# Counting one-hot rows in two bursts of 64 instead of four of 32, in a ring of four PSUM banks

## The chip, the cores and the metric

The kernel runs on one core of one Trainium2 chip. The metric is the device time of one execution in microseconds (us), lower is better; the times given are medians of several runs. The profile is one execution, taken by the hardware profiler; its span (first to last instruction) is shorter than the device time of the same execution.

## The reference, cut to what matters

```python
B, M, N, D, C = (1024, 100, 5000, 256, 625)
bipr = jnp.zeros((b, n + 1), jnp.float32)
bipr = bipr.at[jnp.arange(b)[:, None], x].set(1.0)   # x: 1024 x 100 ids
bipr = bipr[:, :-1]
h = bipr @ W1.T + b1                                 # 1024x5000 by 5000x256
return h @ W2.T + b2                                 # 1024x256 by 256x625
```

Each of 1024 rows has 100 ids; the row's multi-hot vector of 5000 entries goes through two linear layers in float32.

## The kernel before, in words

The 1024 rows are worked in 8 tiles of 128 rows (TILES, TILE). An id is written as high x 128 + low, with low in 0..127 (LO = 128) and high in 0..39 (HI = 40). All engines run their own instruction list, and semaphores tie them; the order of work on each engine is written out by hand.

**Digits and one-hot rows (VectorE).** `cut` (L260) takes the ids of a tile apart into low and high in four small operations; `widen_tile` on ScalarE (L355) writes them as bf16. `one_hot(t, n)` (L278 to 294) compares them with 0, 1, 2, ...: for each row of a block a 100 x 128 matrix of low digits and a 100 x 40 matrix of high digits, two operations per block, both of L289. The blocks of a tile are rows 0 to 64, 64 to 96 and 96 to 128 (BLOCKS; tile 0 has five). `hot` holds a single tile, so a block may be written only when the counts of the same rows of the tile before are done (L284).

**Counts (TensorE).** `count(t, burst)` (L449 to 462): for each row one matmul multiplies the low one-hot matrix (as weights) by the high one-hot matrix, 100x128 by 100x40, which gives how often each of 128 x 40 ids occurs in the row. A burst is 32 rows, in three steps of 11, 11 and 10 rows; each step fills one PSUM bank of a ring (`counts`, COUNT_SLOTS = 3). Before a step TensorE waits until ScalarE has freed the bank (L457), that is, has finished the step that used it last.

**Bits (ScalarE).** `to_bits` (L371 to 381) takes each step's counts through Sign into `bits` (0.0 or 1.0, two tiles' worth).

**First layer (TensorE).** `first_layer(t, lo, hi)` (L468): for each of 40 values of the high digit one matmul of 128x128 bits by 128x512 weights (high and low part of W1 side by side, `w_parts`) into `acc`, one bank for even tiles and one for odd. Tiles 1 to 6 leave the last value of the high digit to GpSimd (`sum_left`, `add_left`, L233 to 251), which gets those eight columns of bits turned by a DMA out to DRAM and back on SyncE's queue (`turn_left_bits`, L173). So a steady tile has 39 such matmuls. Tile 0 is done chunk by chunk as W1 arrives and is split in parts (`first_tile`, L484; `split_high` on ScalarE, L366 to 369; `split_low` on GpSimd, L206).

**The rest of a tile.** ScalarE copies the high half of `acc` out (`take_high`, L383), GpSimd adds the left terms, VectorE adds the low half (`add_halves`, L304); TensorE transposes (`transpose_h`, L502); ScalarE adds b1 (`take_hT`, L390); TensorE multiplies by W2 into `fin` (`second_layer`, L518, 512 + 113 columns in two banks, all in fp32); VectorE adds b2 (`finish`, L307); SyncE stores.

**The order of TensorE in a steady tile** sets everything around the change. While the first layer of tile t+1 runs, the counts of tile t+2 are put in between. HI_BEFORE = [19, 26, 30, 34] says after how many matmuls of the first layer each burst comes (L546 to 556):

```python
for n, before in enumerate(HI_BEFORE):
    first_layer(t + 1, done, before)
    done = before
    if n == 1:
        second_layer(t)
    count(t + 2, n)
    if n == 0:
        transpose_h(t)
first_layer(t + 1, done, HI)
```

VectorE's order is: block 0 of tile t+2, `add_halves(t)`, `cut` of tile t+3, blocks 1 and 2 of tile t+2, `finish(t)` (L328 to 343). ScalarE's is: `take_high(t)`, bits of burst 0, `take_hT(t)`, bits of burst 1, `widen_tile(t+3)`, bits of bursts 2 and 3 (L434 to 442). In the start-up TensorE fills its waits with `keep_warm` matmuls (L464) on the identity matrix, 8 between the bursts of tile 0. The eight PSUM banks are all taken: counts 3, digits 1, `acc` 2, `fin` 2.

Of the kernel before, what the change touches and what calls it, by code (L numbers as in the profile page):

```python
# [5 lines left out]
P = 128  # L6
# [4 lines left out]
TILE = 128  # L11
# [10 lines left out]
COUNT_SLOTS = 3  # L22
STEPS = [(burst + lo, burst + hi) for burst in range(0, TILE, 32) for lo, hi in ((0, 11), (11, 22), (22, 32))]
COUNT_STEPS = len(STEPS)
BURSTS = COUNT_STEPS // COUNT_SLOTS
FIRST_BLOCKS = [(0, 32), (32, 64), (64, 96), (96, 118), (118, 128)]
BLOCKS = [(0, 64), (64, 96), (96, 128)]
# [11 lines left out]
HI_BEFORE = [19, 26, 30, 34]  # L39
WARM_UP = 14  # L40
KEEP_WARM = 8

assert len(HI_BEFORE) == BURSTS and TILES % 2 == 0
# [3 lines left out]
def blocks_of(t):  # L47
    return FIRST_BLOCKS if t == 0 else BLOCKS

# [7 lines left out]
def recommender(nc, ids, w1, b1, w2, b2, out):  # L57
# [4 lines left out]
    with ExitStack() as ctx:  # L62
# [42 lines left out]
        fin = ctx.enter_context(nc.psum_tensor("fin", [P, 2 * BANK], f32))  # L105
# [54 lines left out]
        def _(sp):  # L160
# [12 lines left out]
            def turn_left_bits(t):  # L173

                sp.wait_ge(bits_ready, (t + 1) * COUNT_STEPS)
# [83 lines left out]
        def _(dve):  # L259
# [18 lines left out]
            def one_hot(t, n):  # L278
                lo, hi = blocks_of(t)[n]
                if t > 0:  # L280
                    if n == 0:
                        dve.wait_ge(digits_ready, t)

                    dve.wait_ge(counted, (t - 1) * COUNT_STEPS + hi // 32 * COUNT_SLOTS)  # L284
# [22 lines left out]
            def finish(t):  # L307
                dve.wait_ge(fin_ready, t + 1)
                if t >= 2:
                    dve.wait_ge(y_stored[t % 2], (t // 2) * 16)  # L310
                nc.vector.tensor_tensor(y[:, t % 2, :], fin[:, 0:CLASSES], b2_s[:, :], ALU.add)\  # L311
                    .then_inc(y_ready, 1)
# [20 lines left out]
            for t in range(TILES - 1):  # L333
# [6 lines left out]
                if t + 2 < TILES:  # L340
                    one_hot(t + 2, 1)
                    one_hot(t + 2, 2)
# [10 lines left out]
        def _(act):  # L353
# [17 lines left out]
            def to_bits(t, step):  # L371
                lo, hi = STEPS[step]
                act.wait_ge(counted, t * COUNT_STEPS + step + 1)
                if step == 0 and t >= 2:
# [5 lines left out]
                    counts[:, step % COUNT_SLOTS, 0:(hi - lo) * HI].rearrange("p (b k) -> p k b", k=HI),  # L380
# [18 lines left out]
            def burst_to_bits(t, burst):  # L399
                for step in range(burst * COUNT_SLOTS, (burst + 1) * COUNT_SLOTS):  # L400
                    to_bits(t, step)
# [15 lines left out]
            split_high(3)  # L417
            burst_to_bits(0, 2)
            burst_to_bits(0, 3)
            split_high(4)  # L420
# [8 lines left out]
            widen_tile(2)  # L429
            burst_to_bits(1, 2)  # L430
            load_left(6)
            burst_to_bits(1, 3)
            act.wait_ge(small_landed, 3 * 16)
            for t in range(TILES):  # L434
                take_high(t)
                for burst in range(BURSTS):
# [4 lines left out]
                    if burst == 1 and t + 3 < TILES:  # L441
# [6 lines left out]
        def _(pe):  # L448
            def count(t, burst):  # L449
                made = 0  # L450
                for step in range(burst * COUNT_SLOTS, (burst + 1) * COUNT_SLOTS):
                    if blocks_until(t, STEPS[step][1] - 1) > made:
                        made = blocks_until(t, STEPS[step][1] - 1)
                        pe.wait_ge(hot_ready, made)
                    if t * COUNT_STEPS + step >= COUNT_SLOTS:

                        pe.wait_ge(bits_ready, t * COUNT_STEPS + step - COUNT_SLOTS + 1)  # L457
                    lo, hi = STEPS[step]
# [9 lines left out]
            def first_layer(t, lo, hi):  # L468
                half = t % 2
                if lo == 0:  # L470
                    pe.wait_ge(bits_ready, (t + 1) * COUNT_STEPS)
                    if t >= 2:
                        pe.wait_ge(h_ready, t - 1)
                end = HI - 1 if t in LEFT_TILES else HI
# [33 lines left out]
            def products(t, part, c):  # L508
                lo, hi = BANKS_OF_CLASSES[part]
                return nc.tensor.matmul(fin[:, lo:hi], hT[:, t % 2, c, :], w2_s[:, c, lo:hi],  # L510
# [18 lines left out]
            for burst in range(BURSTS):  # L529
                count(0, burst)  # L530
                if burst < BURSTS - 1:
                    keep_warm(KEEP_WARM)
            pe.wait_ge(bits_ready, COUNT_STEPS)
# [3 lines left out]
            first_tile(9)  # L537
            count(1, 1)
            first_tile(5)
            count(1, 2)  # L540
            first_tile(6)
            first_tile(7)
            count(1, 3)
# [15 lines left out]
            first_layer(t + 1, 0, HI_BEFORE[1])  # L559
# [39 lines left out]
```

## Time and profile before

| what | value |
|---|---|
| median of 3 runs | 140.08 us (139.87 to 140.44) |
| the profiled execution itself | 140.0 us |
| its span | 138.2 us |
| mean granted TensorE clock | 0.997 |
| TensorE matmuls busy | 132.4 us, 96% of the span |
| VectorE busy | 110.0 us, 80% |
| ScalarE busy | 66.9 us, 48% |
| GpSimd busy | 80.0 us, 58% |

In the profile PE is TensorE's matmuls and PEld its weight loads, which overlap them; DVE is VectorE, ACT ScalarE, POOL GpSimd, SP SyncE. The q behind an engine's name marks a record of its sequencer: a wait or the issue of a DMA. Matmul records overlap, since a matmul is shown from its start to a modelled end, so the distance between two starts, not the duration, is what one costs in a stream. A row with xN covers N instructions in a run. In the chain of waits (the chain of work that ended last, followed back from the end) each piece runs from the end of the work before it to its own end.

### The profile page before, as it was taken

How to read it: one execution, taken by the hardware profiler on the slowest of the kernel's cores; microseconds unless marked ns; L12 is line 12 of the kernel's file. 1: busy time of each engine (PE TensorE's matmuls, PEld its weight loads, DVE VectorE, ACT ScalarE, POOL GpSimd, SP SyncE). 2: the span in 40 equal slices, each digit the busy share in tenths (PEclk: the TensorE clock that was granted, in tenths of full speed). 3: DMA queues.
4: the chain of work that ended last, by engine and by line, in shares of the span. 5: the costliest groups of instructions: out<-in, count | busy, mean ns of one | idle time of the engine just before them, and what ended most of it. 6: DMA issues, size and time to landing. Idle time of an engine off the chain costs nothing.

```text
span 138.2 us, 3479 instructions
## 1 busy us (share of the span) xinstructions
PE 132.4 (96%) x1502; PEld 107.4 (78%) x1502; DVE 110.0 (80%) x100; ACT 66.9 (48%) x147; POOL 80.0 (58%) x53
## 2 busy tenths in 40 slices
PE   5999889999999999999999999999999999999990
PEld 5999878887867886878868886788687777888770
DVE  2999999999997999699988999699969994010032
ACT  4499698962419514770548151842386054811110
POOL 2699969995049979804991299324980499020000
PEclk9999999999999999999999999999999999999998
DMA  3999994344612010101002100201020100100004
GB/s 85 358 321 299 350 365 145 81 83 82 66 1 97 1 1 5 75 26 1 0 0 97 2 0 5 93 6 1 0 93 6 4 0 31 67 0 5 0 13 172
DMA packets 14811, 10.49 MB, mean 76 GB/s; under 512 B 6996, under 2 KB 13544, under 8 KB 14796
## 3 DMA queue, kind: packets, MB, share of 16 engines
q1 hardware_dynamic: 13564, 9.09, 22.5%
q10 hardware_dynamic: 1232, 1.18, 5.0%
q8 instruction: 12, 0.20, 0.6%
q14 instruction: 3, 0.02, 0.0%
HBM read 7.69 MB, written 2.58 MB: 74 GB/s over the span
## 4 chain that ended last, share of the span: by engine, by line
PE 95%; ACT 1%; DVE 1%; POOL 1%; issue 0%; POOLq 0%
PE acc L478 47%; PE counts L460 19%; PE fin L510 11%; PE fin L466 9%; PE acc L494 6%; PE acc L505 1%; PE acc L489 1%; PE counts L515 1%; ACT bits L378 1%; DVE y L349 1%; POOL ident L203 0%; POOL digit L199 0%; POOL ident L201 0%; POOLq L203 0%; POOLq L199 0%
## 5 line engine op out<-in xcount | busy, mean ns | idle before, releaser
L289 DVE TENSOR_TENSOR hot<-lows,digit_bank 100x4096 bf16<-100x4096 bf16 (+3 forms) x26 | 72.1, 2772 | 5.4 <-ACT highs L355 5.3
L478 PE MATMUL acc<-w_parts,bits 128*128 128x512 f32 x274 | 69.1, 399 | 0.0
L378 ACT ACTIVATE bits<-counts 128x440 fp32r<-128x440 f32 (+1 forms) x96 | 44.7, 546 | 49.6 <-PE counts L460 49.6
L478 PEld LDWEIGHTS acc<-w_parts,bits 128*128 128x128 f32 x274 | 49.1, 188 | 9.7 <-issue 0.2
L460 PEld LDWEIGHTS counts<-hot 100*128 100x128 bf16 x1024 | 29.0, 96 | 5.8 <-issue 5.6
L460 PE MATMUL counts<-hot 100*128 100x40 bf16 x1024 | 31.3, 180 | 0.0
L238 POOL TENSOR_TENSOR left_terms<-w_left,left_bits 128x2048 f32<-128x2048 f32 x6 | 21.6, 3604 | 16.2 <-DMA left_bits<-left_dram 16.2
L245 POOL TENSOR_TENSOR left_terms<-left_terms 128x1024 f32<-128x1024 f32 (+2 forms) x18 | 26.3, 1459 | 1.4
L289 DVE TENSOR_TENSOR hot<-highs,digit_bank 100x1280 bf16<-100x1280 bf16 (+3 forms) x26 | 25.1, 965 | 0.0
L210 POOL TENSOR_TENSOR w_parts<-w_place,w_parts 128x1024 fp32r<-128x1024 f32 x10 | 23.5, 2382 | 1.3 <-ACT w_parts L368 1.3
L510 PE MATMUL fin<-w_s,hT 128*128 128x512 f32 (+1 forms) x56 | 16.4, 432 | 0.0
L251 POOL TENSOR_TENSOR h_high<-h_high,left_terms 128x256 f32<-128x256 f32 x6 | 4.4, 735 | 19.7 <-ACT h_high L387 19.7
L304 DVE TENSOR_TENSOR h<-acc,h_high 128x256 f32<-128x256 f32 x8 | 3.4, 419 | 14.2 <-ACT h_high L387 8.0
L510 PEld LDWEIGHTS fin<-w_s,hT 128*128 128x128 f32 x56 | 9.3, 190 | 6.4 <-issue 5.8
L466 PE MATMUL fin<-ident 128*128 128x128 f32 x76 | 12.3, 332 | 1.7 <-POOL ident L203 1.7
L466 PEld LDWEIGHTS fin<-ident 128*128 128x128 f32 x76 | 11.6, 243 | 1.7 <-POOL ident L203 1.7
L368 ACT ACTIVATE w_parts<-w_place 128x1024 fp32r<-128x1024 f32 x10 | 10.2, 1067 | 1.8 <-DMA w_place<-w 1.8
L494 PE MATMUL acc<-w_parts,bits 128*128 128x512 f32 x36 | 9.3, 402 | 0.9 <-ACT bits L378 0.9
L393 ACT ACTIVATE hT<-acc,b_s 128x128 f32<-128x128 f32 x16 | 5.0, 377 | 6.9 <-PE acc L505 6.9
L494 PEld LDWEIGHTS acc<-w_parts,bits 128*128 128x128 f32 x36 | 6.4, 188 | 2.3 <-ACT bits L378 1.0
L311 DVE TENSOR_TENSOR y<-fin,b_s 128x625 f32<-128x625 f32 x7 | 5.6, 802 | 2.2 <-PE fin L510 2.2
L387 ACT ACTIVATE h_high<-acc 128x256 f32<-128x256 f32 x8 | 3.1, 384 | 5.2 <-PE acc L478 4.9
(36 smaller groups left out, 34.8 us busy)
## 6 DMA issues: line engine op xcount, KB each, us to landing
w_place<-w SPq DMA_DIRECT2D x10, 512.0 KB, 9.7
out<-y SPq DMA_DIRECT2D x7, 312.5 KB, 2.6
w_left<-w ACTq DMA_DIRECT2D x4, 256.0 KB, 8.6
w_s<-w SPq DMA_DIRECT2D x1, 625.0 KB, 7.7
b_s<-b SPq DMA_DIRECT2D x1, 312.5 KB, 7.6
ids_i<-ids SPq DMA_DIRECT2D x1, 300.0 KB
out<-y ACTq DMA_DIRECT2D x1, 128.0 KB, 2.1
out<-y SPq DMA_DIRECT2D x1, 128.0 KB, 2.2
```

The lines of the kernel that those rows point to most:

```text
L210: nc.gpsimd.tensor_tensor(w_parts[:, chunk(c), 1, :], w1_s[:, chunk(c), :], w_parts[:, chunk(c), 0, :].bitcast(f32), ALU.subtract)\
L238: nc.gpsimd.tensor_tensor(left_terms[:, :, :], w_left[:, :, :], left_bits[:, t % 2, :].unsqueeze(2).broadcast_to([TILE, LEFT, D]), ALU.mult)\
L245: nc.gpsimd.tensor_tensor(left_terms[:, 0:many, :], left_terms[:, 0:many, :], left_terms[:, many:2 * many, :], ALU.add).then_inc(left_chai ...
L289: last = nc.vector.tensor_tensor(hot[:, lo:hi, at:at + width].rearrange("m b (v w) -> m b v w", w=2), digits[:, rows, :].unsqueeze(2).broa ...
L311: nc.vector.tensor_tensor(y[:, t % 2, :], fin[:, 0:CLASSES], b2_s[:, :], ALU.add)\
L368: nc.scalar.activation(w_parts[:, chunk(c), 0, :], w1_s[:, chunk(c), :], ACT.Copy)\
L378: nc.scalar.activation(bits[:, t % 2, :, lo:hi], counts[:, step % COUNT_SLOTS, 0:(hi - lo) * HI].rearrange("p (b k) -> p k b", k=HI), ACT. ...
L460: last = nc.tensor.matmul(counts[:, step % COUNT_SLOTS, (r - lo) * HI:(r - lo + 1) * HI], hot[:, r, 0:LO], hot[:, r, LO:LO + HI], start=Tr ...
L466: nc.tensor.matmul(fin[:, 0:P], ident[:, :], ident[:, :], start=True, stop=True)
L478: last = nc.tensor.matmul(acc[:, half * BANK:(half + 1) * BANK], bits[:, half, k, :], w_parts[:, k].rearrange("p x d -> p (x d)"), start=( ...
L494: last = nc.tensor.matmul(acc[:, 0:BANK], bits[:, 0, k, :], w_parts[:, k].rearrange("p x d -> p (x d)"), start=(k == 0), stop=(last_one an ...
L510: return nc.tensor.matmul(fin[:, lo:hi], hT[:, t % 2, c, :], w2_s[:, c, lo:hi], start=(c == 0), stop=(c == D_HALVES - 1))
```

## The change

It counts a tile, from tile 2 on, in two bursts of 64 rows, each of six steps (11, 11, 11, 11, 10, 10 rows), in a ring of four PSUM banks. A burst thus uses each of two banks twice, and its fifth and sixth steps wait for the bits of its own first and second step. Tile 0 keeps four bursts of 32 rows, tile 1 gets one of 64 and two of 32. The one-hot blocks of a tile become rows 0 to 64 and 64 to 128 from tile 2 on. The bursts come after 15 and 31 matmuls of the first layer. The fourth bank comes from `fin`: the products' last 113 columns now go into the upper half of the tile's own `acc` bank, so `finish` takes two operations, and `first_layer(t)` waits for `finish(t - 2)`. In ScalarE's order `widen_tile(t+3)` moves ahead of the bits of the last burst, `split_high(4)` moves ahead of the bits of tile 0's third burst, and one load of `w_left` moves. The last `keep_warm` of tile 0 has 5 matmuls for 8. In the last tile's first layer the transposes come after 20 matmuls instead of 26.

```diff
--- before.py
+++ after.py
@@ -19,12 +19,22 @@
 
 
 
-COUNT_SLOTS = 3
-STEPS = [(burst + lo, burst + hi) for burst in range(0, TILE, 32) for lo, hi in ((0, 11), (11, 22), (22, 32))]
-COUNT_STEPS = len(STEPS)
-BURSTS = COUNT_STEPS // COUNT_SLOTS
+
+
+COUNT_SLOTS = 4
+SHORT_STEPS, LONG_STEPS = [0, 11, 22, 32], [0, 11, 22, 33, 44, 54, 64]
+
+
+def burst_from(row, ends):
+    return [(row + lo, row + hi) for lo, hi in zip(ends, ends[1:])]
+
+
+EARLY_BURSTS = [burst_from(row, SHORT_STEPS) for row in range(0, TILE, 32)]
+SECOND_BURSTS = [burst_from(0, LONG_STEPS), burst_from(64, SHORT_STEPS), burst_from(96, SHORT_STEPS)]
+BURSTS = [burst_from(row, LONG_STEPS) for row in (0, 64)]
 FIRST_BLOCKS = [(0, 32), (32, 64), (64, 96), (96, 118), (118, 128)]
-BLOCKS = [(0, 64), (64, 96), (96, 128)]
+SECOND_BLOCKS = [(0, 64), (64, 96), (96, 128)]
+BLOCKS = [(0, 64), (64, 128)]
 
 
 
@@ -36,16 +46,31 @@
 LEFT_TILES = range(1, TILES - 1)
 
 
-HI_BEFORE = [19, 26, 30, 34]
+HI_BEFORE = [15, 31]
 WARM_UP = 14
-KEEP_WARM = 8
-
-assert len(HI_BEFORE) == BURSTS and TILES % 2 == 0
+
+KEEP_WARM = [8, 8, 5]
+
+assert len(HI_BEFORE) == len(BURSTS) and TILES % 2 == 0
 assert LEFT == 8 and CHUNK_HI * CHUNKS == HI and 11 * HI <= BANK
 
 
 def blocks_of(t):
-    return FIRST_BLOCKS if t == 0 else BLOCKS
+    return (FIRST_BLOCKS, SECOND_BLOCKS)[t] if t < 2 else BLOCKS
+
+
+def bursts_of(t):
+    return (EARLY_BURSTS, SECOND_BURSTS)[t] if t < 2 else BURSTS
+
+
+def steps_of(t):
+    return [step for burst in bursts_of(t) for step in burst]
+
+
+def steps_until(t, row=TILE - 1):
+
+    earlier = sum(len(steps_of(u)) for u in range(t))
+    return earlier + 1 + [lo <= row < hi for lo, hi in steps_of(t)].index(True)
 
 
 def blocks_until(t, row):
@@ -102,7 +127,12 @@
         wrap_psum = digit_bank[0:IDS, TILE:2 * TILE]
         id_psum = digit_bank[0:IDS, 2 * TILE:3 * TILE].bitcast(i32)
         acc = ctx.enter_context(nc.psum_tensor("acc", [TILE, 2 * BANK], f32))
-        fin = ctx.enter_context(nc.psum_tensor("fin", [P, 2 * BANK], f32))
+        fin = ctx.enter_context(nc.psum_tensor("fin", [P, BANK], f32))
+
+        def products_psum(t, part):
+
+            lo, hi = BANKS_OF_CLASSES[part]
+            return fin[:, lo:hi] if part == 0 else acc[:, t % 2 * BANK + D:t % 2 * BANK + D + hi - lo]
 
         hT_psum = [acc[:, half * BANK:half * BANK + D].rearrange("p (c b) -> p c b", c=D_HALVES)
                    for half in range(2)]
@@ -172,7 +202,7 @@
 
             def turn_left_bits(t):
 
-                sp.wait_ge(bits_ready, (t + 1) * COUNT_STEPS)
+                sp.wait_ge(bits_ready, steps_until(t))
                 sp.dma_start(left_dram[:, :], bits[0:LEFT, t % 2, HI - 1, :].bitcast(f32)).then_inc(left_stored, 16)
                 n = LEFT_TILES.index(t)
                 sp.wait_ge(left_stored, 16 * (n + 1))
@@ -281,7 +311,7 @@
                     if n == 0:
                         dve.wait_ge(digits_ready, t)
 
-                    dve.wait_ge(counted, (t - 1) * COUNT_STEPS + hi // 32 * COUNT_SLOTS)
+                    dve.wait_ge(counted, steps_until(t - 1, hi - 1))
                 rows = slice(t * TILE + lo, t * TILE + hi)
                 for digits, at, width in ((lows, 0, LO), (highs, LO, HI)):
                     if t == 0 and n == 0 and digits is highs:
@@ -308,8 +338,9 @@
                 dve.wait_ge(fin_ready, t + 1)
                 if t >= 2:
                     dve.wait_ge(y_stored[t % 2], (t // 2) * 16)
-                nc.vector.tensor_tensor(y[:, t % 2, :], fin[:, 0:CLASSES], b2_s[:, :], ALU.add)\
-                    .then_inc(y_ready, 1)
+                for part, (lo, hi) in enumerate(BANKS_OF_CLASSES):
+                    last = nc.vector.tensor_tensor(y[:, t % 2, lo:hi], products_psum(t, part), b2_s[:, lo:hi], ALU.add)
+                last.then_inc(y_ready, 1)
 
             dve.wait_ge(const_made, 1)
             nc.vector.tensor_copy(digit_bank[:, 0:LO // 2].bitcast(i32), digit[:, :].bitcast(i32))\
@@ -339,7 +370,6 @@
                     cut_past_gpsimd(t + 3)
                 if t + 2 < TILES:
                     one_hot(t + 2, 1)
-                    one_hot(t + 2, 2)
                     finish(t)
             add_halves(TILES - 1)
             finish(TILES - 2)
@@ -368,16 +398,15 @@
                 nc.scalar.activation(w_parts[:, chunk(c), 0, :], w1_s[:, chunk(c), :], ACT.Copy)\
                     .then_inc(w_high_ready, 1)
 
-            def to_bits(t, step):
-                lo, hi = STEPS[step]
-                act.wait_ge(counted, t * COUNT_STEPS + step + 1)
-                if step == 0 and t >= 2:
+            def to_bits(t, lo, hi):
+                act.wait_ge(counted, steps_until(t, lo))
+                if lo == 0 and t >= 2:
                     act.wait_ge(acc_ready, t - 1)
                     if t - 2 in LEFT_TILES:
                         act.wait_ge(left_landed[t % 2], 16 * (LEFT_TILES.index(t - 2) // 2 + 1))
                 nc.scalar.activation(
                     bits[:, t % 2, :, lo:hi],
-                    counts[:, step % COUNT_SLOTS, 0:(hi - lo) * HI].rearrange("p (b k) -> p k b", k=HI),
+                    counts[:, (steps_until(t, lo) - 1) % COUNT_SLOTS, 0:(hi - lo) * HI].rearrange("p (b k) -> p k b", k=HI),
                     ACT.Sign).then_inc(bits_ready, 1)
 
             def take_high(t):
@@ -397,8 +426,8 @@
                 last.then_inc(hT_ready, 1)
 
             def burst_to_bits(t, burst):
-                for step in range(burst * COUNT_SLOTS, (burst + 1) * COUNT_SLOTS):
-                    to_bits(t, step)
+                for lo, hi in bursts_of(t)[burst]:
+                    to_bits(t, lo, hi)
 
             def load_left(n):
 
@@ -415,9 +444,9 @@
             split_high(2)
             burst_to_bits(0, 1)
             split_high(3)
+            split_high(4)
             burst_to_bits(0, 2)
             burst_to_bits(0, 3)
-            split_high(4)
             for c in range(5, CHUNKS - 1):
                 split_high(c)
             burst_to_bits(1, 0)
@@ -427,18 +456,17 @@
             burst_to_bits(1, 1)
             load_left(4)
             widen_tile(2)
+            load_left(6)
             burst_to_bits(1, 2)
-            load_left(6)
-            burst_to_bits(1, 3)
             act.wait_ge(small_landed, 3 * 16)
             for t in range(TILES):
                 take_high(t)
-                for burst in range(BURSTS):
+                for burst in range(len(BURSTS)):
                     if t + 2 < TILES:
                         burst_to_bits(t + 2, burst)
                     if burst == 0:
                         take_hT(t)
-                    if burst == 1 and t + 3 < TILES:
+                    if burst == 0 and t + 3 < TILES:
                         widen_tile(t + 3)
             lo, hi = LAST_PIECES[1]
             act.wait_ge(y_ready, TILES + 1)
@@ -448,14 +476,14 @@
         def _(pe):
             def count(t, burst):
                 made = 0
-                for step in range(burst * COUNT_SLOTS, (burst + 1) * COUNT_SLOTS):
-                    if blocks_until(t, STEPS[step][1] - 1) > made:
-                        made = blocks_until(t, STEPS[step][1] - 1)
+                for lo, hi in bursts_of(t)[burst]:
+                    if blocks_until(t, hi - 1) > made:
+                        made = blocks_until(t, hi - 1)
                         pe.wait_ge(hot_ready, made)
-                    if t * COUNT_STEPS + step >= COUNT_SLOTS:
-
-                        pe.wait_ge(bits_ready, t * COUNT_STEPS + step - COUNT_SLOTS + 1)
-                    lo, hi = STEPS[step]
+                    step = steps_until(t, lo) - 1
+                    if step >= COUNT_SLOTS:
+
+                        pe.wait_ge(bits_ready, step - COUNT_SLOTS + 1)
                     for r in range(lo, hi):
                         last = nc.tensor.matmul(counts[:, step % COUNT_SLOTS, (r - lo) * HI:(r - lo + 1) * HI],
                                                 hot[:, r, 0:LO], hot[:, r, LO:LO + HI], start=True, stop=True)
@@ -468,9 +496,11 @@
             def first_layer(t, lo, hi):
                 half = t % 2
                 if lo == 0:
-                    pe.wait_ge(bits_ready, (t + 1) * COUNT_STEPS)
+                    pe.wait_ge(bits_ready, steps_until(t))
                     if t >= 2:
                         pe.wait_ge(h_ready, t - 1)
+
+                        pe.wait_ge(y_ready, t - 1)
                 end = HI - 1 if t in LEFT_TILES else HI
                 for k in range(lo, min(hi, end)):
                     if t == 1 and k % CHUNK_HI == 0:
@@ -507,7 +537,7 @@
 
             def products(t, part, c):
                 lo, hi = BANKS_OF_CLASSES[part]
-                return nc.tensor.matmul(fin[:, lo:hi], hT[:, t % 2, c, :], w2_s[:, c, lo:hi],
+                return nc.tensor.matmul(products_psum(t, part), hT[:, t % 2, c, :], w2_s[:, c, lo:hi],
                                         start=(c == 0), stop=(c == D_HALVES - 1))
 
             def last_products(n, c):
@@ -526,21 +556,20 @@
 
             pe.wait_ge(const_made, 3)
             keep_warm(WARM_UP)
-            for burst in range(BURSTS):
+            for burst in range(len(EARLY_BURSTS)):
                 count(0, burst)
-                if burst < BURSTS - 1:
-                    keep_warm(KEEP_WARM)
-            pe.wait_ge(bits_ready, COUNT_STEPS)
+                if burst < len(EARLY_BURSTS) - 1:
+                    keep_warm(KEEP_WARM[burst])
+            pe.wait_ge(bits_ready, steps_until(0))
             for c in range(5):
                 first_tile(c)
             count(1, 0)
             first_tile(9)
+            first_tile(5)
             count(1, 1)
-            first_tile(5)
-            count(1, 2)
             first_tile(6)
             first_tile(7)
-            count(1, 3)
+            count(1, 2)
             first_tile(8, last_one=True)
             pe.wait_ge(small_landed, 3 * 16)
             for t in range(TILES - 2):
@@ -556,9 +585,9 @@
                 first_layer(t + 1, done, HI)
 
             t = TILES - 2
-            first_layer(t + 1, 0, HI_BEFORE[1])
+            first_layer(t + 1, 0, HI // 2)
             transpose_h(t)
-            first_layer(t + 1, HI_BEFORE[1], HI)
+            first_layer(t + 1, HI // 2, HI)
 
             pe.wait_ge(hT_ready, TILES - 1)
             pe.wait_ge(y_ready, TILES - 2)
```

## Rows read from the trace of the kernel before

**Rows 1.** Page, parts 1 and 4: TensorE's busy time; shares of the chain by engine.
```profile
PE 132.4 (96%) x1502; PEld 107.4 (78%) x1502; DVE 110.0 (80%) x100; ACT 66.9 (48%) x147; POOL 80.0 (58%) x53
...
PE 95%; ACT 1%; DVE 1%; POOL 1%; issue 0%; POOLq 0%
```

**Rows 2.** Chain of waits, 65 to 81 us, one steady tile: start us, us, what.
```profile
65.95 0.82 PE counts L460 x32
66.77 0.27 PE acc L505 x2
67.04 1.62 PE acc L478 x7
68.66 2.15 PE fin L510 x8
70.81 0.81 PE counts L460 x32
71.62 1.01 PE acc L478 x4
...
74.46 0.82 PE counts L460 x32
75.28 5.54 PE acc L478 x24
80.83 0.82 PE counts L460 x32
```

**Rows 3.** Timeline of one burst on TensorE and its first two bits operations on ScalarE.
```profile
74.30 0.98 PE L460 MATMUL counts<-hot 100*128 100x40 bf16 x32
...
74.79 0.54 ACT L378 ACTIVATE bits<-counts 128x440 fp32r<-128x440 f32 x1 [0.40 <-PE counts L460]
...
75.22 0.57 ACT L378 ACTIVATE bits<-counts 128x440 fp32r<-128x440 f32 x1
```

**Rows 4.** Timeline, 17 to 18 us: bits that TensorE waits for, and its next weight load.
```profile
17.17 0.50 ACT L378 ACTIVATE bits<-counts 128x400 fp32r<-128x400 f32 x1
...
17.72 0.19 PEld L494 LDWEIGHTS acc<-w_parts,bits 128*128 128x128 f32 x1 [1.04 <-ACT bits L378]
```

**Rows 5.** Timeline of VectorE in one steady tile, 62 to 74 us.
```profile
62.56 1.48 DVE L289 TENSOR_TENSOR hot<-highs,digit_bank 100x2560 bf16<-100x2560 bf16 x1
63.96 0.42 DVE L304 TENSOR_TENSOR h<-acc,h_high 128x256 f32<-128x256 f32 x1
...
65.35 2.28 DVE L289 TENSOR_TENSOR hot<-lows,digit_bank 100x4096 bf16<-100x4096 bf16 x1
...
71.20 0.80 DVE L311 TENSOR_TENSOR y<-fin,b_s 128x625 f32<-128x625 f32 x1
73.15 4.42 DVE L289 TENSOR_TENSOR hot<-lows,digit_bank 100x8192 bf16<-100x8192 bf16 x1 [1.14 <-ACT highs L355]
```

**Rows 6.** Timeline of VectorE near the end: an addition over 113 columns.
```profile
134.34 0.28 DVE L349 TENSOR_TENSOR y<-counts,b_s 128x113 f32<-128x113 f32 x1 [0.56 <-PE counts L515]
```

**Rows 7.** Timeline and DMA view of the start-up, then ScalarE, VectorE and the chain behind.
```profile
4.28 0.76 SPq L165 DMA_DIRECT2D w_place<-w  x1
...
w_place<-w SPq DMA_DIRECT2D x1, 512.0 KB, 9.5
...
17.54 4.86 ACT L368 ACTIVATE w_parts<-w_place 128x1024 fp32r<-128x1024 f32 x5
...
27.07 0.43 ACT L355 ACTIVATE highs<-ids_i 100x256 bf16<-100x256 int32 x1
...
28.68 4.41 DVE L289 TENSOR_TENSOR hot<-lows,digit_bank 100x8192 bf16<-100x8192 bf16 x1
...
31.73 4.42 PE acc L478 x19
```

**Rows 8.** TensorE's sequencer at two waits (L457, L473): last numbers are their starts, us.
```profile
L457 PEldq EVENT_SEMAPHORE  x1: 51/51/51, 73.6 to 73.6; - x1
...
L473 PEldq EVENT_SEMAPHORE  x1: 51/51/51, 74.8 to 74.8; - x1
```

## The prediction

> **What bounds the kernel now.** I read the page first. TensorE is busy for 96% of the span and holds 95% of the chain that ended last [rows 1]; VectorE's 80%, GpSimd's 58% and ScalarE's 48% lie beside it. So only what changes TensorE's own stream counts, unless another engine becomes late. Next I read that chain over one steady tile [rows 2]. It has no piece of another engine: a tile is 14.88 us (80.83 less 65.95) of TensorE alone, made of four bursts of 32 counts at 0.82 (25.6 ns a matmul), 39 first-layer matmuls in pieces of 7, 4, 4 and 24, two transposes (0.27) and the products (2.15). The pieces also show what a burst costs besides its own matmuls. Behind a burst 4 matmuls take 1.01 us and 24 take 5.54, so 20 more take 4.53, or 0.227 each; 4 would be 0.91, and 0.10 us is lost once behind each burst. Last I read how ScalarE empties one burst [rows 3]: the burst starts at 74.30, the first step's bits run from 74.79 to 75.33, the second's from 75.22 to 75.79. Per step it is 0.43 us on ScalarE against 11 x 0.0256 = 0.28 on TensorE. With three banks and three steps that never matters inside a burst; with four banks and six steps it does.
>
> **Fewer bursts.** A tile has two bursts for four. Burst 0 is followed by the transposes in both orders, so two 0.10 losses go: first-layer pieces of 16 and 23 matmuls replace 7, 4, 4 and 24. The matmuls themselves are the same in number. Saved: 0.20 us a tile in the six steady periods (the loop over t = 0 to 5), 1.2 us, and 0.10 in tile 1.
>
> **The ring inside a burst.** Steps 1 to 4 (rows 0 to 44) have free banks, since the burst before has long been emptied. Step 5 starts at row 44, 44 x 0.0256 = 1.13 us into the burst, and needs the first step's bits: 75.33 - 74.30 = 1.03. From the end of a bits operation to the weight load that waits for it the trace shows 17.67 to 17.72, 0.05 us [rows 4]: 1.08, and the weight load goes about one short matmul ahead, at 1.10. So step 5 just passes. Step 6 starts at row 54, 1.38 us, and needs the second step's bits: 75.79 - 74.30 = 1.49, with the 0.05 it is 1.54, and with one matmul's pace between weight load and matmul 1.57. TensorE stands still for 0.19 us. The low end is 0.15 (matmul at 1.54, less a burst that runs a little slower); the high end is 0.29, if the stop costs once more what a change of kind costs, 0.10 [rows 2]. I take 0.19, since the row of a wait that ended [rows 4] shows no more than 0.05 of its own. Nothing hides this: the chain is TensorE's. Queued behind the wait are the last 10 rows, then the transposes or the first layer; all move with it. Two bursts a tile: +0.38.
>
> **Sum of a period:** -0.20 + 0.38 = +0.18, so 15.06 for 14.88, and 6 x 0.18 = +1.1 us.
>
> **VectorE.** The one-hot blocks become two of 64 rows; a 64-row block is 4.42 + 1.48 less a small overlap, 5.8 us [rows 5], and a 32-row pair at the third and fourth place cost 5.85 (65.35 to 71.20), so nothing is gained or lost there. `finish` in two operations adds at most 0.28 [rows 6] to 0.80. What is new is a loop: now VectorE starts the next tile's block 0 at 73.15 after waiting 1.14 for ScalarE's widened digits [rows 5]; `widen_tile` comes earlier in the new order, so that wait goes, and VectorE waits for the products instead. From their end to the next burst 0 VectorE needs 0.05 + 0.9 to 1.1 + 5.8 + 0.05 = 6.8 to 7.0; TensorE needs a burst (1.64 + 0.19) and 23 matmuls (5.54 - 0.23 = 5.31), 7.1. Covered by 0.1 to 0.3 us; without the ring's stall it would be a tie. Block 1 starts where `cut` ends and is ready some 0.8 before burst 1. Cost taken: nothing.
>
> **ScalarE and the new waits.** Six bits operations end 0.49 + 6 x 0.43 + 0.1 = 3.2 us after a burst's start. `take_hT` follows burst 0's and is done before 3.9; the products come at 1.83 + 0.27 + 16 x 0.23 = 5.8. The last burst's bits at 3.2 are wanted by the next first layer at 1.83 + 8 x 0.23 + 0.1 = 3.8, so the cover is 0.6. That first layer's new wait for `finish(t - 2)`, and its acc bank, are covered too: the additions end about 1.1 after the products, the first layer comes at 3.7 after them. SyncE's copies of the left bits start from the same event and GpSimd's order is untouched. The products' 113 columns in `acc` cost what they cost in `fin`. Three `keep_warm` fewer save TensorE nothing, as it waits there for bits.
>
> **The start-up** [rows 7]. The first layer of tile 0 starts when the last bits of tile 0 end (17.67). Now `split_high(4)` stands ahead of six of these operations. Its chunk lands 4.28 + 9.5 = 13.8, a copy is 4.86 / 5 = 1.0, then 6 x 0.43: 17.5, a gain of 0.2. Tile 1 loses one burst's 0.10 and gains one stall of 0.19: its first layer starts about 0.1 earlier. But `widen_tile(2)` still follows tile 1's second burst, and this is now rows 64 to 96, later by one 32-row burst, one stall and four matmuls less the gain: 0.82 + 0.19 + 0.91 - 0.2 = 1.7. The widening ends at 27.50 + 1.7 = 29.2 instead of 27.50, while VectorE is free at 28.68; block 0 of tile 2 is ready at 29.2 + 5.8 = 35.0, plus 0.1 to the matmul. TensorE's first layer of tile 1 is at 31.73 in the chain, whose pieces lie 0.16 behind the matmuls' starts (74.46 against 74.30 [rows 2, 3]); so it would want the block at 31.57 - 0.1 + 15 x 0.23 = 34.9, and before it passed that point at 35.0. So 35.1 against 35.0: +0.1, with -0.3 and +0.3 as ends. The last tile's transposes at 20 instead of 26 are bound by nothing near: 0.
>
> **Total:** 140.0 (the profiled execution, span 138.2 and 1.8 around it) + 1.1 + 0.1 = 141.2. The median of the runs is 0.1 above that execution: **141.3 us**. Own range of this case: 6 x (0.30 - 0.20) - 0.3 = +0.3 to 6 x (0.58 - 0.20) + 0.3 = +2.6, so 140.4 to 142.7.
>
> **Rivals.** (A) The ring frees in time and no stall is seen: the bits of step 2 would have to end 0.1 to 0.2 sooner than in [rows 3], or TensorE to reach row 54 later. For it: step 5 does pass, by 0.02. Against it: 1.49 against 1.38 is plain arithmetic of two rows. Then 6 x -0.20 - 0.1, of which the VectorE loop, a tie by then, gives back up to 0.3: -1.0, 139.1 us. Chance 0.17. (B) The stall is about 0.10, what a burst saves; the decisive point is whether the bits of step 2 end by 1.40 after the burst's start. Then 0 + 0.1: 140.2 us. Chance 0.17. (C) TensorE's sequencer can't feed a run longer than 32. No run here is longer, and part of each may have been queued under the matmuls ahead. From the wait at 73.6 to the one at 74.8 it went through 32 counts and 5 first-layer matmuls with their weight loads, 33 ns each at most [rows 8]. At that pace and with nothing queued ahead, a burst of 64 is 2.11 for 1.64, and 13 bursts give +6: 147 us. Against it: at 33 ns even a short queue ahead covers most of 64 rows, and the pace is an upper bound. Chance 0.04.
>
> The Trainium skill speaks against the change more strongly: TensorE: Matmul & The Clock Gate, section "Wait — 56ns, not 53.3ns?", says that with hardware decode off the sequencer spends about 62 ns on each matmul, which then bounds short ones. By that rule a burst of 64 would be 4.0 us, an estimate from that page, and 13 bursts would add some 30 us. By that rule: this trace disagrees, with 37 matmuls passed in 1.2 us, 33 ns each.
>
> **How the numbers follow.** Within 0.5% (0.7 us, about what a measurement of this kernel can tell from no change) the forecast's case holds 0.62 in all, 0.04 of it inside the 0.7. Chances: forecast 0.62, A 0.17, B 0.17, C 0.04. Faster 0.17; same 0.17 + 0.04 = 0.21; slower 0.58 + 0.04 = 0.62. For the range: C (0.04), the lower half of A (0.08) and the top of the forecast's case (0.04) are left out: 139.6 to 142.6.
>
> **What the profile will show.** Right: in a burst of 64 one gap of about 0.2 us on TensorE ahead of its last 10 rows, named as a wait for ScalarE's bits, twice a tile; a steady period near 15.06; two pieces of 16 and 23 first-layer matmuls; VectorE idle ahead of `finish`, and no wait for the widened digits; the first layer of tile 0 near 17.5. Wrong: no gap in the burst (A or B), a pace of counts above 26 ns in its second half (C), a wait of the counts for VectorE in every tile (the loop is longer than worked out), or a start-up off by more than 0.3.

## The result, and the profile after

The changed kernel takes 140.83 us in the median of 11 runs (140.53 to 142.45), the kernel before beside it 140.22 (139.87 to 140.44): the ratio is 1.0064, with a 95% interval of 1.0047 to 1.0081, so 0.7 to 1.1 us slower. Every ratio here leaves out the executions that are over 1.5% above the fastest of the same kernel. The profiled execution took 140.55 us, the second shortest of the eleven, for 140.0 before; its span is 138.7 (138.2 before).

The chain of waits over one steady tile of the changed kernel, in the columns of [rows 2] (the last row of such a stretch can be cut off by its end, as x36 for a burst of 64 here):

```profile
65.07 1.38 PE counts L488 x54
66.45 0.01 issue
66.46 0.42 PE counts L488 x10
66.88 0.27 PE acc L535 x2
67.15 3.68 PE acc L508 x16
...
72.98 1.37 PE counts L488 x54
...
74.35 0.42 PE counts L488 x10
74.77 5.32 PE acc L508 x23
80.09 0.92 PE counts L488 x36
```

The period is 80.09 - 65.07 = 15.02 us, for 14.88 in [rows 2]. Each burst falls in two pieces: 54 rows at 25.6 ns, then 10 rows in 0.42 us where 10 x 0.0256 = 0.26 would do. The 0.16 us over it is TensorE standing still ahead of the sixth step. The chain hardly marks it (0.01 "issue"), since the records of the matmuls already running, 0.18 long each, reach over the gap; the piece that is too long is what shows it. The first layer gives back what was expected: 16 and 23 matmuls in 3.68 and 5.32.

What ends the gap stands on ScalarE's timeline for the same burst (it starts at 64.92):

```profile
64.92 1.97 PE L488 MATMUL counts<-hot 100*128 100x40 bf16 x64
65.40 0.54 ACT L407 ACTIVATE bits<-counts 128x440 fp32r<-128x440 f32 x1 [3.30 <-PE counts L488]
65.83 0.57 ACT L407 ACTIVATE bits<-counts 128x440 fp32r<-128x440 f32 x1
...
66.46 0.10 PEld L488 LDWEIGHTS counts<-hot 100*128 100x128 bf16 x1
66.46 0.19 PE L488 MATMUL counts<-hot 100*128 100x40 bf16 x1
```

The last two rows are the 55th weight load and its matmul. The first step's bits end 65.94 - 64.92 = 1.02 us into the burst, before row 44 is reached at 1.13; the second's end at 66.40, 1.48 in, after row 54 would have come at 1.38. The weight load that waited for them starts 0.05 later, and the matmul with it, 1.54 in.

The start-up, again by the chain:

```profile
3.97 9.39 DMA w_place<-w
...
13.38 1.06 ACT w_parts L398
14.44 2.67 ACT bits L407 x6
...
17.15 4.83 PE acc L524 x20
...
31.17 3.66 PE acc L508 x15
...
34.86 0.19 PE counts L488
```

The first layer of tile 0 starts at 17.15 instead of 17.72 [rows 4], and the chain now goes through the DMA of W1's fifth chunk: transfer, copy and six bits operations follow each other without a break. Tile 1's first layer is at 31.17 instead of 31.73 [rows 7].

### The profile page after: what moved, and what is told of

The parts are those of the page before. It is cut to its first block, busy times and chain, and to the rows that moved or that the text cites. A ratio compares the mean times of both kernels' runs of the same rounds, so it can differ in the third digit from the quotient of the medians.

```text
span 138.7 us, 3448 instructions
## 1 busy us (share of the span) xinstructions
PE 133.0 (96%) x1496; PEld 108.7 (78%) x1496; DVE 109.7 (79%) x95; ACT 66.4 (48%) x147; POOL 80.2 (58%) x53
## 4 chain that ended last, share of the span: by engine, by line
PE 85%; DMA 7%; ACT 3%; SPq 2%; DVE 1%; issue 0%
PE acc L508 46%; PE counts L488 18%; PE fin L540 9%; DMA w_place<-w 7%; PE acc L524 6%; PE acc L540 2%; ACT bits L407 2%; PE acc L535 1%; SPq L195 1%; PE acc L519 1%; PE counts L545 1%; ACT w_parts L398 1%; SPq L194 1%; DVE y L379 1%
## 5 line engine op out<-in xcount | busy, mean ns | idle before, releaser
L319 DVE TENSOR_TENSOR hot<-lows,digit_bank 100x8192 bf16<-100x8192 bf16 (+3 forms) x20 | 71.1, 3557 | 0.3 <-issue 0.3
L508 PE MATMUL acc<-w_parts,bits 128*128 128x512 f32 x274 | 66.1, 395 | 0.0
L407 ACT ACTIVATE bits<-counts 128x440 fp32r<-128x440 f32 (+1 forms) x96 | 43.0, 551 | 48.0 <-PE counts L488 48.0
L508 PEld LDWEIGHTS acc<-w_parts,bits 128*128 128x128 f32 x274 | 50.4, 188 | 10.5 <-issue 0.4
L319 DVE TENSOR_TENSOR hot<-highs,digit_bank 100x2560 bf16<-100x2560 bf16 (+3 forms) x20 | 24.2, 1211 | 0.0
L540 PE MATMUL fin<-w_s,hT 128*128 128x512 f32 x28 | 13.3, 593 | 0.0
L494 PE MATMUL fin<-ident 128*128 128x128 f32 x70 | 11.4, 332 | 1.7 <-POOL ident L233 1.7
L342 DVE TENSOR_TENSOR y<-fin,b_s 128x512 f32<-128x512 f32 x7 | 4.8, 692 | 10.3 <-PE acc L540 8.7
L494 PEld LDWEIGHTS fin<-ident 128*128 128x128 f32 x70 | 10.7, 243 | 1.7 <-POOL ident L233 1.7
L524 PE MATMUL acc<-w_parts,bits 128*128 128x512 f32 x36 | 9.4, 404 | 0.6 <-ACT bits L407 0.6
L524 PEld LDWEIGHTS acc<-w_parts,bits 128*128 128x128 f32 x36 | 6.5, 188 | 1.9 <-ACT bits L407 0.7
L540 PEld LDWEIGHTS fin<-w_s,hT 128*128 128x128 f32 x28 | 5.1, 189 | 3.4 <-issue 2.9
```

What stands on the lines that cost most here:

```text
L319: last = nc.vector.tensor_tensor(hot[:, lo:hi, at:at + width].rearrange("m b (v w) -> m b v w", w=2), digits[:, rows, :].unsqueeze(2).broa ...
L407: nc.scalar.activation(bits[:, t % 2, :, lo:hi], counts[:, (steps_until(t, lo) - 1) % COUNT_SLOTS, 0:(hi - lo) * HI].rearrange("p (b k) -> ...
L494: nc.tensor.matmul(fin[:, 0:P], ident[:, :], ident[:, :], start=True, stop=True)
L508: last = nc.tensor.matmul(acc[:, half * BANK:(half + 1) * BANK], bits[:, half, k, :], w_parts[:, k].rearrange("p x d -> p (x d)"), start=( ...
L524: last = nc.tensor.matmul(acc[:, 0:BANK], bits[:, 0, k, :], w_parts[:, k].rearrange("p x d -> p (x d)"), start=(k == 0), stop=(last_one an ...
L540: return nc.tensor.matmul(products_psum(t, part), hT[:, t % 2, c, :], w2_s[:, c, lo:hi], start=(c == 0), stop=(c == D_HALVES - 1))
```

## Experiments

All ratios are to the kernel before, run beside the experiment.

**e1_short_first: is the gap ScalarE's second step?** The same burst with small steps first, so that the first banks come free sooner.

```diff
-SHORT_STEPS, LONG_STEPS = [0, 11, 22, 32], [0, 11, 22, 33, 44, 54, 64]
+SHORT_STEPS, LONG_STEPS = [0, 11, 22, 32], [0, 8, 16, 28, 40, 52, 64]
...
-assert LEFT == 8 and CHUNK_HI * CHUNKS == HI and 11 * HI <= BANK
+assert LEFT == 8 and CHUNK_HI * CHUNKS == HI and 12 * HI <= BANK
```

> The changed kernel with other step sizes in a 64-row burst: 8, 8, 12, 12, 12, 12 rows instead of 11, 11, 11, 11, 10, 10; nothing else. Theory (ring stall): the second step's bits then end near 1.18 us after the burst's start, the sixth step begins at row 52, 1.33 us, so the gap of 0.19 us between two counts goes. Period 15.03 - 2 x 0.16 = 14.71 us, total 13 x 0.16 = 2.1 us less than the changed kernel: about 138.7 us, under the kernel before as well. Rival (VectorE's loop, from the end of the products over finish and the 64-row block to the next burst, is just behind and takes over): the gap goes but counts then wait for VectorE in every tile, period 14.85 to 14.95, total 139.5 to 140.

Measured: 138.47 us, ratio 0.9911 (0.9895 to 0.9927). The chain over the same stretch:

```profile
64.38 1.64 PE counts L488 x64
...
72.11 1.62 PE counts L488 x64
73.74 5.35 PE acc L508 x23
79.08 0.93 PE counts L488 x36
```

64 rows stand in one piece of 1.64, and the period is 79.08 - 64.38 = 14.70. Against the changed kernel's ratio it is 1.5% (2.1 us) less, 13 stalls of 0.16. Other step sizes alone turn a loss of 0.6% into a gain of 0.9%. The rival falls: VectorE's block of the same burst, in the timeline,

```profile
62.57 1.48 DVE L319 TENSOR_TENSOR hot<-highs,digit_bank 100x2560 bf16<-100x2560 bf16 x1
...
64.22 1.79 PE L488 MATMUL counts<-hot 100*128 100x40 bf16 x64
```

ends at 64.05 and the burst starts at 64.22: the loop is still covered, by 0.17 us. In the changed kernel this is 0.32: the same block ends at 64.60 and the burst starts at 64.92.

```profile
63.12 1.48 DVE L319 TENSOR_TENSOR hot<-highs,digit_bank 100x2560 bf16<-100x2560 bf16 x1
```

**e4_three_banks: a dose of the stall.**

```diff
-COUNT_SLOTS = 4
+COUNT_SLOTS = 3
```

> The changed kernel with a ring of three banks instead of four, nothing else: a dose of the suspected stall. Theory: the fourth step waits for the first step's bits (1.02 + 0.05 against 0.85), the fifth for the second's (1.54), the sixth for the third's (1.94 + 0.05 = 1.99), so a 64-row burst ends 0.45 us later than with four banks: 13 x 0.45 = +5.8 us, 146.5 us, period 15.9. Rival (a wait in the ring is mostly hidden behind TensorE's queue): under +2 us.

Measured: 146.74 us, ratio 1.0499 (1.0483 to 1.0514). One burst in the chain:

```profile
76.07 0.29 PE counts L488 x11
...
76.38 0.55 ACT bits L407
76.93 0.05 issue
76.97 0.45 PE counts L488 x11
...
77.45 0.42 PE counts L488 x10
...
77.90 0.42 PE counts L488 x10
78.32 5.32 PE acc L508 x23
```

The "..." are pauses of 0.02 to 0.03. Here the wait is long enough for the chain to go through ScalarE by name. 78.32 - 76.07 = 2.25 us a burst, against 1.79 with four banks: 0.46 each, 13 x 0.46 = 6.0 us; the ratio says 4.3% more than the changed kernel's, the same 6.0. Nothing of it is hidden.

**e2_three_bursts: no bank twice in a burst, one burst more.**

```diff
-BURSTS = [burst_from(row, LONG_STEPS) for row in (0, 64)]
+BURSTS = [burst_from(0, [0, 11, 22, 33, 44]), burst_from(44, [0, 11, 22, 33, 44]), burst_from(88, [0, 10, 20, 30, 40])]
-HI_BEFORE = [15, 31]
+HI_BEFORE = [15, 30, 33]
```

> The changed kernel with three bursts of 44, 44 and 40 rows from tile 2 on, four steps each, so that no burst uses a bank twice; placed after 15, 30 and 33 first-layer matmuls. Theory: no stall inside (0.32 us a tile saved), one more change of kind (0.10 lost): period 15.03 - 0.32 + 0.10 = 14.81, total about 139.4 us (tile 1 keeps its one stall). Rival (long bursts cost nothing in the ring, the changed kernel's loss is elsewhere in the tile): period 15.03 + 0.10 = 15.13, 141.3 us.

Measured: 139.18 us, ratio 0.9967 (0.9944 to 0.9991). In its chain a period runs from 80.09 to 94.88:

```profile
80.09 1.13 PE counts L488 x44
...
87.09 1.11 PE counts L488 x44
88.20 0.79 PE acc L508 x3
88.99 1.03 PE counts L488 x40
90.01 4.86 PE acc L508 x21
94.88 1.13 PE counts L488 x44
```

14.79 us: 0.23 under the changed kernel, which is two stalls less (0.32) and one change of kind more (0.09).

**e12_filled: is the gap idle time?** One first-layer matmul goes between the fifth and the sixth step.

```diff
-            def count(t, burst):
+            def count(t, burst, filler=None):
                 made = 0
                 for lo, hi in bursts_of(t)[burst]:
+                    if filler and (lo, hi) == bursts_of(t)[burst][-1]:
+                        filler()
...
-                    count(t + 2, n)
+                    count(t + 2, n, lambda: first_layer(t + 1, before, before + 1))
+                    done = before + 1
```

with HI_BEFORE = [14, 30].

> The changed kernel with one first-layer matmul moved from ahead of each burst of tiles 2 to 7 to between its fifth and sixth step. Theory (the 0.16 us ahead of the sixth step is plain idle time, and a change of kind costs 0.10): the stall is filled, one change more is paid, 12 x (0.10 - 0.16) = -0.7 us against the changed kernel: ratio 1.002, period 14.91 us. Rival (what stands there is not idle time but work of the queue, such as weight loads after a wait): nothing gained, or 12 x 0.10 = 1.2 us lost.

Measured: 140.23 us, ratio 1.0011 (0.9995 to 1.0027), for 1.0064 and 1.0072 (e7) of the changed kernel.

```profile
79.77 1.38 PE counts L490 x54
81.15 0.32 PE acc L510
81.47 0.27 PE counts L490 x10
...
94.66 1.38 PE counts L490 x54
```

The matmul takes 0.32 with its change of kind, 0.09 over the 0.23 of one in a stream, and the last ten rows are back at 0.27. Period 94.66 - 79.77 = 14.89. So the gap was idle time, and what fills it is worth what it lasts less a change of kind.

**e8_short_bursts: the rest of the change without the long bursts.**

```diff
-BURSTS = [burst_from(row, LONG_STEPS) for row in (0, 64)]
+BURSTS = EARLY_BURSTS
-BLOCKS = [(0, 64), (64, 128)]
+BLOCKS = SECOND_BLOCKS
-HI_BEFORE = [15, 31]
+HI_BEFORE = [19, 26, 30, 34]
```

(and VectorE's third block and `widen_tile` where they were before).

> The changed kernel with four bursts of 32 rows again from tile 2 on, in the same places as before, with the ring of four banks, the 113 columns in acc, the two-part finish and the new start-up kept. Theory (only burst length and ring matter to the steady tile; the other parts cost nothing): period 14.90 us as before, against 15.03 of the changed kernel, and the total 0.2 to 0.5 us under the kernel before through the start-up. Rival (the products in the acc bank or the two-part finish cost TensorE or VectorE something in each tile): period over 14.95, total at or above the kernel before.

Measured: 139.81 us, ratio 0.9987 (0.9968 to 1.0005). A period in its chain:

```profile
80.54 0.82 PE counts L489 x32
...
83.26 1.72 PE fin L541 x4
84.97 0.43 PE acc L541 x4
...
95.42 0.59 PE counts L489 x23
```

14.88 us, and the products in two banks 1.72 + 0.43 = 2.15, as in [rows 2]. The fourth bank, the columns in `acc`, the second wait and the two-part `finish` cost nothing that shows in a period. (Tile 1 keeps its one burst of 64 here and in e10.)

**e3_old_startup and e10_short_old_start: the start-up.**

```diff
             split_high(3)
-            split_high(4)
             burst_to_bits(0, 2)
             burst_to_bits(0, 3)
+            split_high(4)
...
-KEEP_WARM = [8, 8, 5]
+KEEP_WARM = [8, 8, 8]
```

> The changed kernel with the start-up of before: split_high(4) behind the bits of tile 0's last burst again, and 8 keep_warm matmuls for 5. Theory (the start-up is what the change gained, 0.4 to 0.6 us, and the steady tiles are worth +0.13 each): the first layer of tile 0 starts 0.5 us later, the total is 0.3 to 0.5 us above the changed kernel: 141.1. Rival (the gain in the start-up came from an earlier landing of W1's fifth chunk in that one profile, not from the order): no difference, within 0.1 us. The spread of the runs also tells: if the order ties the first layer to the chunk's landing, the changed kernel spreads (140.5 to 141.4) and this one doesn't.

Measured: 141.07 us, ratio 1.0095 (1.0081 to 1.0109), 0.2% to 0.3% over the changed kernel's, with runs from 140.92 to 141.19. The same edit made to e8_short_bursts:

> The kernel of e8_short_bursts with the start-up order of before: of the change there are left the ring of four banks, the 113 columns in acc, the two-part finish, tile 1's single burst of 64 and the places of widen_tile and load_left. Theory (all of this costs nothing in the steady tiles, the 64-row burst in tile 1 some 0.07 and the late widening of tile 2 some 0.1 to 0.2): ratio 1.000 to 1.002, and runs within 0.6 us of each other, since the spread of e8_short_bursts came with split_high(4). Rival (the spread is the left bits' or the ring's): it stays.

Measured: 140.07 us, ratio 1.0005 (0.9996 to 1.0015), runs from 139.81 to 140.48. These two pairs say 0.2 to 0.4 us for the new start-up, but their intervals touch or overlap, and of the two pairs below e6 and e5 differ by 0.2%, e9 and e11 by 0.1%. Without it and the long bursts of tiles 2 to 7 nothing of the change is seen in the time.

The profiles show why it is uncertain. In the one of e2_three_bursts the same chunk landed late:

```profile
4.41 9.71 DMA w_place<-w
...
14.14 1.06 ACT w_parts L398
15.20 2.54 ACT bits L407 x6
...
17.79 2.34 PE acc L524 x9
```

Its copy starts at 14.14 for 13.38 in the changed kernel, and the first layer at 17.79 for 17.15. In the nine profiles with the new order (changed kernel, e1, e2, e4, e5, e7, e8, e11, e12) the first layer starts 3.65 to 3.8 us behind the start of this copy, between 17.15 and 17.79. In the five with the old order (kernel before, e3, e6, e9, e10) it starts between 17.63 and 17.76. So the new order ties TensorE to the chunk's landing: in these profiles that gave up to 0.6 us and once cost 0.1, and the changed kernel's own profile has the earliest landing of the nine.

**e7_changed_again.**

> The changed kernel itself once more, on the chip and beside the runs of the others: ratio to the kernel before 1.006 (0.8 us more), with runs spread over 1 us as in the first series if the spread belongs to the kernel; 0.3 us if it belonged to that chip.

Measured: 140.81 us, ratio 1.0072 (1.0049 to 1.0095), runs from 140.62 to 141.40, beside a kernel before that ran from 139.67 to 140.41. The loss repeats. The spread of 0.8 us is close to the 0.7 of the kernel before there, so it says little by itself.

**e5_widen_early and e6_both: the late digits of tile 2, and the two start-ups again.** Both on top of e1_short_first; e6 also has the old start-up order of e3.

```diff
+            widen_tile(2)
             burst_to_bits(1, 1)
             load_left(4)
-            widen_tile(2)
```

> The kernel of e1_short_first with widen_tile(2) ahead of the bits of tile 1's second burst instead of behind them. Theory: in e1_short_first the first burst of tile 2 starts when VectorE's block 0 is done (34.84, the block started at 28.96, 0.3 us after VectorE was free), so this wait for the widened digits goes: block 0 starts at 28.66, and the burst 0.2 to 0.3 us earlier, at about 34.55: 0.2 to 0.3 us less than e1_short_first's ratio to the kernel before (0.991), about 0.989. Rival: TensorE's own stream (tile 1's first layer) would not have been earlier anyway: no change, 0.991.

> The kernel of e5_widen_early with the start-up order of before (split_high(4) behind tile 0's last bits, 8 keep_warm for 5). Theory: half a microsecond later in a run where W1's fifth chunk lands early, but not tied to that landing: 0.3 us above e5_widen_early in the median and all runs within 0.4 us of each other, where e5 has some 1 us above its median. Rival: the landing sets the start in both orders, so the spread stays.

Measured: e5 138.57 us, 0.9908 (0.9877 to 0.9938); e6 138.79 us, 0.9929 (0.9901 to 0.9957). The gain of 0.2 us from earlier digits is not to be seen in the ratios (0.9911 without it), and the intervals are 0.3% wide to each side. The profiles show it. This is the first weight load of tile 2's burst 0, in e1, in the changed kernel and in e5:

```profile
34.84 0.24 PEld L488 LDWEIGHTS counts<-hot 100*128 100x128 bf16 x7 [0.48 <-DVE hot L319]
...
34.85 0.24 PEld L488 LDWEIGHTS counts<-hot 100*128 100x128 bf16 x7 [0.45 <-DVE hot L319]
...
34.86 0.22 PEld L488 LDWEIGHTS counts<-hot 100*128 100x128 bf16 x6 [0.26 <-issue]
```

The 0.26 is what stands there without any wait for VectorE. So TensorE waited about 0.2 us for the late block in the first two, and with the earlier digits no more. That e5's burst comes no sooner is the landing again: its copy of the fifth chunk starts at 13.89, for 13.69 in e1.

e6 has five runs from 138.64 to 138.92 and one of 139.94; e5 has them from 138.02 to 139.49. The profile of e5 fell on one of its slower executions (139.13 us), and shows in one tile the largest loss of this kind in the profiles, in the timeline of VectorE, GpSimd and TensorE:

```profile
49.95 0.73 POOL L281 TENSOR_TENSOR h_high<-h_high,left_terms 128x256 f32<-128x256 f32 x1
50.71 0.42 DVE L334 TENSOR_TENSOR h<-acc,h_high 128x256 f32<-128x256 f32 x1 [1.32 <-POOL h_high L281]
...
56.43 1.48 DVE L319 TENSOR_TENSOR hot<-highs,digit_bank 100x2560 bf16<-100x2560 bf16 x1
57.97 1.21 PE L488 MATMUL counts<-hot 100*128 100x40 bf16 x41 [0.50 <-DVE hot L319]
```

GpSimd's left terms of tile 1 come at 50.68, VectorE waits 1.32 us for them, the 64-row block behind that wait is done at 57.91, and the burst comes late: the period around it, from 49.56 to 64.95, is 15.39 us for 14.70 in e1, so 0.7 us is lost (the row says 0.50, as the records of the matmuls ahead reach into the pause). The profile of e2 has the same in small: VectorE waits 1.13 us there and the period is 14.92 for 14.79. The left bits of that tile go out and back by DMA behind the loads of `w_left`; in this execution they were back at 41.5 us, in e1's at 39.4 and in the changed kernel's at 39.9.

**e9_no_left_1 and e11_no_left_1_new_start: tile 1 without GpSimd.** TensorE does the last high digit of tile 1 too; e9 on top of e6, e11 on top of e5.

```diff
-LEFT_TILES = range(1, TILES - 1)
+LEFT_TILES = range(2, TILES - 1)
...
-            turn_left_bits(1)
```

> The kernel of e6_both (old start-up order) with GpSimd's share taken away from tile 1: its last high digit is done by TensorE as in tiles 0 and 7 (one more first-layer matmul, 0.23 us). Theory (the outliers come from the left bits of tile 1, which go out and back by DMA behind the loads of w_left: where they land late, add_halves(1), the 64-row block 1 behind it and so the second burst of tile 3 are late): all runs within 0.5 us of each other, median 0.2 us above e6_both's, ratio 0.9945. Rival (the outliers come from elsewhere): runs up to 1 us above the median as before.

> The kernel of e5_widen_early (new start-up order, split_high(4) ahead of tile 0's third burst) with tile 1 done by TensorE alone, as in e9_no_left_1. If the spread of the changed kernel comes from the left bits of tile 1 alone, it closes here too: within 0.5 us. If the order in the start-up ties TensorE to the landing of W1's fifth chunk, it stays near 1 us and the difference to e9_no_left_1 shows what that order brings or costs (median 0.2 us less than e9 at best).

Measured: e9 138.87 us, 0.9924 (0.9911 to 0.9936), five runs from 138.70 to 139.08; e11 138.80 us, 0.9918 (0.9899 to 0.9936), six runs from 138.38 to 139.29. With the old order and no left terms in tile 1 the runs lie within 0.4 us; with the new order 0.9 us stays. That fits two sources. Both are seen in profiles: the left bits' DMA (0.7 us in e5's), and the landing of W1's fifth chunk (0.64 us between the first layers' earliest and latest start). Whether they make up all of the spread isn't shown: five or six runs are few, e6 had one outlier in six, and e3, with the old order and the left terms of tile 1, none in four.

## Why the prediction was right, and where its terms were off

- **The burst's own cost, 0.10 each.** e2 gives 0.09, e12 0.09, and 14.88 (e8) against 14.70 (e1) for two bursts less 0.09 each. Right.
- **Step 5 passes, step 6 waits.** Right in place: one short pause, after row 54 in all 13 bursts of 64. In size 0.16 for 0.19: the term added one matmul's pace between the weight load that had waited and its matmul. In the trace the weight load that waited and its matmul start together (66.46); the piece of ten rows is 0.42, not 0.45. The prediction's low end, 0.15, was worked out that way. The period was 15.02 for 15.06, a loss of 0.8 us over six tiles instead of 1.1. The profile does not name the wait in the changed kernel, as the prediction said it would; ScalarE's timeline gives it, and e4 names it.
- **The start-up.** Its mechanism held and its size missed, even in sign: +0.1 was predicted, -0.2 came in the profiled execution. This goes by the starts of burst 0 of tile 2, 34.86 against 35.99 less four matmuls, 35.07. The term that was off is the landing: 13.4, not 13.8, so that ScalarE's chain ended at 17.10 instead of 17.5. The range of the step, -0.3 to +0.3, held it, but that the chunk landed early is luck: in e2's profile the same first burst comes at 35.46. The late digits did bind, as predicted: VectorE's block 0 starts at 28.98 (29.2 was expected), ends at 34.80, and TensorE waits for it (the rows under e5).
- **VectorE's loop.** Covered, as predicted: by 0.32 less the 0.05 of the handover, at the upper end of 0.1 to 0.3. Without the stall a tie was expected, and e1 still has 0.17 less 0.05; VectorE's side was taken a little too long. The digits' wait is gone and VectorE waits 1.31 for the products instead.
- **Parts costed at nothing.** The bank moved out of `fin`, the new wait and the second addition were nothing (e8, e10). What this list lacked is slack: the block of 64 rows stands whole behind `add_halves`, so that a late GpSimd can reach TensorE. It cost 0.7 us in the profile of e5 and 0.1 in that of e2. That a block of 32 rows would have left room is argued and not shown.
- **Rivals.** The time alone does not decide: 140.83 lies halfway between B's 140.2 and the forecast's 141.3. A falls by the measured gap and its three tests (removed, filled, enlarged); B by its own decisive point, since the second step's bits end 1.48 into the burst and not by 1.40. But the stall of 0.16 lies between B's 0.10 and the forecast's 0.19. C falls: 54 rows run at 25.6 ns without a break, and 64 in e1. The Trainium skill, TensorE: Matmul & The Clock Gate, section "Wait — 56ns, not 53.3ns?", also says that two matmuls never start less than about 25 ns apart, however small they are; by that rule the trace agrees, at 25.6 for 40 columns. The 62 ns that the same section gives for hardware decode off are not seen in a run twice as long as any before either.
- **Sum.** In the profiles: -0.2 up to burst 0 of tile 2, five periods of +0.13 to burst 0 of tile 7 (110.00 against 110.47 less four matmuls, 109.56), and +0.1 from there to the end are +0.5, the difference of the spans. +1.2 was predicted; the ratio says 0.7 to 1.1. So the forecast was 0.7 too high in the profiles: 12 x 0.03 by the size of the stall, and 0.3 by the start-up.

## What to carry to other kernels

A ring that is emptied while it is filled needs its own timetable: write down when each slot comes free and when it is wanted, to a tenth of a microsecond, before lengthening the burst. Where the consumer is slower than the producer, make the first steps small and the last ones large: the same four banks then cover a burst that even steps do not. And a merged block that saves a handover also joins everything queued behind it to the lateness of what stands ahead; so does work moved ahead of a chain, as the copy of W1's fifth chunk here, which gains where the chunk lands early and hands TensorE the spread of the landing.

## What the runs showed of the hardware

A weight load that had waited for ScalarE started 0.05 us after the bits' end (66.40 and 66.46), and its short matmul started with it, where in the running stream of 40-column matmuls the weight load is 0.025 us ahead of its own. A change from 40-column bf16 matmuls to 512-column fp32r ones and back costs 0.09 us once (e2, e12, and e8 against e1). With two bits operations of 11 x 40 columns starting 0.43 us apart and TensorE taking 0.28 us for the same rows, even steps stalled a ring of four banks at the sixth step.
